# A mixer step reordered: scores of the next pair behind dec times x, the out product in the step after

## The diff under test

TensorE's step gets a new order. The scores of pair n+1 are made in step n, behind dec times x; the out product of pair n runs in step n+1, between projections B and X. y builds up in the second half of bank 3 instead of bank 4, and the increments of the state stand in 64 columns each. On VectorE the decay arguments, `wb_sum` and the low out weights of the next pair move ahead of the states, the halo's copy moves ahead of y, and the late modulation and gate pieces stand between y and `y_lo`; the gate row's matmul goes to bank 0 and its first piece is read ahead of y. On ScalarE the exponential of the next pair's decay stands behind `y_hi`.

```diff
@@ -681,11 +681,12 @@
                         half = slice(HD * a, HD * (a + 1))
                         ins = nc.scalar.activation(e_cum[j][half, :], cum_b[j][half, a, :], ACT.Exp, scale=-1.0)
                     ins.then_inc(ecum_ready, 1)
-                    decay(nxt)
                 act.wait_ge(y_ready, cur + 1)
                 since(act, out_psum, cur - 1)
                 since(act, ylo_ready, cur - 1)
                 nc.scalar.copy(y_hi[i][:], y_raw[i][:]).then_inc(yhi_ready, 1)
+                if nxt is not None:
+                    decay(nxt)
                 since(act, ystats_done, 2 * (cur - 1))
                 nc.scalar.activation(y_sq[i][:], y_raw[i][:], ACT.Square).then_inc(ysq_ready, 1)
                 if nxt is not None:
@@ -969,6 +970,11 @@
                             .then_inc(mixed_ready, 1)
                 if nxt is not None:
                     gamma_sum(nxt)
+                if nxt is not None:
+                    beta_sum(nxt)
+                    dve.wait_ge(cum_loaded[nxt % 2], cum_loads(nxt))
+                    decay_args(nxt, lambda a, part: cum_b[nxt % 2][:, a, part])
+                    out_low(nxt)
                 if cur is not None:
 
                     i = u % 2
@@ -982,7 +988,7 @@
                             before, decay = (state_in[half, u, half], end_decay[half, 2 * u + a:2 * u + a + 1]) if c == 0 else \
                                 (state[i][half, c - 1, half], e_cum[i][half, c * P - 1:c * P])
                             nc.vector.scalar_tensor_tensor(state[i][half, c, half], before, decay,
-                                                           ps[3][half, P * (c + 1) + HD * a:P * (c + 1) + HD * (a + 1)],
+                                                           ps[3][half, P + HD * c:P + HD * (c + 1)],
                                                            ALU.mult, ALU.add).then_inc(state_step, 1)
                 if nxt is None:
 
@@ -991,10 +997,10 @@
                         dve.wait_ge(wsums_psum, n + 1)
                         nc.vector.tensor_tensor(row[:], bank[:], gate_a[:], ALU.mult).then_inc(done, 1)
                 if nxt is not None:
-                    beta_sum(nxt)
-                    dve.wait_ge(cum_loaded[nxt % 2], cum_loads(nxt))
-                    decay_args(nxt, lambda a, part: cum_b[nxt % 2][:, a, part])
-                    out_low(nxt)
+                    halo_by_token(nxt)
+                if cur == GA_AT:
+                    dve.wait_ge(mod_psum, GA + 1)
+                    gate_part(0, gate_a, ps[0], 0)
                 if cur is not None:
                     i = u % 2
                     dve.wait_ge(y_psum, u + 1)
@@ -1003,25 +1009,22 @@
                     since(dve, ystats_done, 2 * (u - 1))
                     since(dve, ysq_ready, u - 1)
                     nc.vector.scalar_tensor_tensor(y_raw[i][:], xT[i][:], col[:, COL_SKIP + u:COL_SKIP + u + 1],
-                                                   ps[4][:, 0:OWN], ALU.mult, ALU.add).then_inc(y_skip, 1)
+                                                   ps[3][:, OWN:2 * OWN], ALU.mult, ALU.add).then_inc(y_skip, 1)
                     dve.wait_ge(y_skip, u + 1)
                     dve.wait_ge(gate_ready, u + 1)
                     nc.vector.scalar_tensor_tensor(y_raw[i][:], y_raw[i][:], 0.5, gate[i][:], ALU.mult, ALU.mult)\
                         .then_inc(y_ready, 1)
+                    if 1 <= u - GA_AT < KT:
+                        gate_part(u - GA_AT, gate_a, None, 0)
+                    if u < KT * (GB - GA):
+                        late_mod(GA + u // KT, u % KT)
                     dve.wait_ge(y_ready, u + 1)
                     dve.wait_ge(yhi_ready, u + 1)
                     since(dve, out_psum, u - 1)
                     nc.vector.tensor_tensor(y_lo[i][:], y_raw[i][:], y_hi[i][:].bitcast(F32), ALU.subtract)\
                         .then_inc(ylo_ready, 1)
                 if nxt is not None:
-                    halo_by_token(nxt)
                     gate_product(nxt)
-                if cur is not None and 0 <= cur - GA_AT < KT:
-                    if cur == GA_AT:
-                        dve.wait_ge(mod_psum, GA + 1)
-                    gate_part(cur - GA_AT, gate_a, ps[5], 0)
-                if cur is not None and cur < KT * (GB - GA):
-                    late_mod(GA + cur // KT, cur % KT)
 
             def carried():
                 for j in range(EARLIER):
@@ -1295,52 +1298,86 @@
                                                    skip_group_check=True)
                 return ins
 
+            def scores(n):
+
+                pe.wait_ge(cT_ready, n + 1)
+                since(pe, mixed_ready, 2 * n)
+                for c in range(OC):
+                    part = slice(c * P, (c + 1) * P)
+                    for a in range(2):
+                        head = slice(HD * a, HD * (a + 1))
+                        ins = nc.tensor.matmul(ps[4 + a][:, part], lhsT=bT[n % 2][head, part], rhs=cT[n % 2][head, part],
+                                               start=True, stop=True)
+                ins.then_inc(scores_psum, 1)
+
+            def out_product(n):
+
+                i, last = n % 2, n == PAIRS - 1
+                pe.wait_ge(yhi_ready, n + 1)
+                pe.wait_ge(ohi_ready, n + 1)
+                pe.wait_ge(olo_ready, n + 1)
+                if n == 0:
+                    pe.wait_ge(cols_ready, 2)
+                for c in range(OC):
+                    part = slice(c * P, (c + 1) * P)
+                    nc.tensor.matmul(ps[6 + c][:], lhsT=y_hi[i][:, part], rhs=o_hi[i][:], start=n == 0, stop=False)
+                    nc.tensor.matmul(ps[6 + c][:], lhsT=y_hi[i][:, part], rhs=o_lo[i][:], start=False, stop=False)
+                    if last and c == 0:
+                        pe.wait_ge(ysq_ready, PAIRS)
+                        y_means(None, y_sq[i], False).then_inc(ystat_psum, 1)
+                pe.wait_ge(ylo_ready, n + 1)
+                for c in range(OC):
+                    ins = nc.tensor.matmul(ps[6 + c][:], lhsT=y_lo[i][:, c * P:(c + 1) * P], rhs=o_hi[i][:],
+                                           start=False, stop=last)
+                ins.then_inc(out_psum, 1)
+
             def step(cur, nxt):
...
+                u, i = cur, cur % 2
+                chunks = [slice(c * P, (c + 1) * P) for c in range(OC)]
+                pe.wait_ge(xT_ready, u + 1)
+                pe.wait_ge(bT_ready, u + 1)
+
+                pe.wait_ge(xhalo_ready, u + 1)
+                pe.wait_ge(bhalo_ready, u + 1)
+                since(pe, y_skip, u)
+                for part in chunks:
+                    nc.tensor.transpose(ps[2][:, part], xT[i][:, part], ident[:])
+                nc.tensor.transpose(ps[3][:, 0:P], bT[i][:, 0:P], ident[:]).then_inc(tok_psum, 1)
+
+                if u == 0:
+                    pe.wait_ge(decay_arg, 1)
+                    pe.wait_ge(ecum_ready, 1)
+                    scores(0)
                 if nxt is not None:
                     since(pe, cT_ready, nxt)
+                    since(pe, gate_step, int(u > GA_AT))
                     project(B_, nxt, 0, bT_psum)
-                if cur is not None:
-
-                    pe.wait_ge(btok_ready, u + 1)
-                    pe.wait_ge(xtok_ready, u + 1)
-                    for c, (b, x_by) in enumerate(((b_halo[i][:], x_halo[i][:]), (b_tok[i][:], x_tok[i][:, 0, :]))):
-                        for a in range(2):
-                            head = slice(HD * a, HD * (a + 1))
-                            ins = nc.tensor.matmul(ps[3][head, P * (c + 1) + HD * a:P * (c + 1) + HD * (a + 1)],
-                                                   lhsT=b[:, head], rhs=x_by[:, head], start=True, stop=True)
-                    ins.then_inc(dstate_psum, 1)
-                    pe.wait_ge(mixed_ready, 2 * (u + 1))
-                    for c, part in enumerate(chunks):
-                        for a in range(2):
-                            head = slice(HD * a, HD * (a + 1))
-                            nc.tensor.matmul(ps[4][head, part], lhsT=x_tok[i][:, c, head], rhs=dec[i][:, a, part],
-                                             start=c == 0, stop=False, skip_group_check=True)
+                if u > 0:
+                    out_product(u - 1)
+                if nxt is not None:
+                    since(pe, gate_ready, nxt)
+                    project(X_, nxt, 1, xT_psum)
+                    pe.wait_ge(bT_ready, nxt + 1)
+                    project(C_, nxt, 0, cT_psum)
+
+                pe.wait_ge(btok_ready, u + 1)
+                pe.wait_ge(xtok_ready, u + 1)
+                pe.wait_ge(mixed_ready, 2 * (u + 1))
+                for c, part in enumerate(chunks):
+                    for a in range(2):
+                        head = slice(HD * a, HD * (a + 1))
+                        nc.tensor.matmul(ps[3][head, OWN + c * P:OWN + (c + 1) * P], lhsT=x_tok[i][:, c, head],
```

(38 more changed lines are left out.)

## The computation

```python
zxbca = x @ W_in.T                       # x_t, z_t, b_t, c_t: 32 heads of 64; a_log: one rate per head
decay = jnp.exp(-jnp.exp(a_log))
def step(states, inp):
    xt, bt, ct, dec = inp
    states = states * dec[:, :, None, None] + xt[..., None] * bt[:, :, None, :]
    yt = jnp.einsum('bhpn,bhn->bhp', states, ct) + xt * D
    return (states, yt)
...
y = y * jax.nn.silu(z_t)
y = (y - mu) * jax.lax.rsqrt(var + EPS) * gamma + beta
return y @ W_out.T
...
x = x + ga * attn(layernorm(x) * (1 + ca) + sa)
x = x + gb * ffn(layernorm(x) * (1 + cb) + sb)     # 512 -> 2048, gelu, -> 512
```

## Where the time went without the edit

| | before |
|---|---|
| median of 3 runs | 293.36 us (292.84 to 295.77) |
| the profiled execution | 293.98 us |
| its span, slowest core | 292.1 us (cores 286.7 to 292.1) |
| TensorE busy | 276.4 us (95%) |
| VectorE busy | 221.4 us (76%) |
| GpSimd busy | 169.6 us (58%) |
| ScalarE busy | 151.1 us (52%) |
| share of the chain that ended last | TensorE 81%, VectorE 10% |
| granted TensorE clock, 60 to 210 us | 1.00 |

### Profiler output for the unedited kernel

One profiled execution on the slowest core, in us unless ns is written; L12 is line 12 of the kernel. 1 busy time (PEld: TensorE's weight loads), 2 busy tenths in 40 slices (PEclk: granted clock), 3 DMA queues, 4 the chain that ended last, 5 costly groups with the idle time before them and its releaser, 6 DMA issues.

```text
span 292.1 us, 6218 instructions; the slowest of 8 cores (286.7 to 292.1 us)
## 1 busy us (share of the span) xinstructions
PE 276.4 (95%) x2097; PEld 248.8 (85%) x2097; DVE 221.4 (76%) x450; ACT 151.1 (52%) x332; POOL 169.6 (58%) x156
## 2 busy tenths in 40 slices
PE   7999999799999999999999999999999979999991
PEld 7899998598898898988988988989977968997970
DVE  5408389788998888898888799978986965675643
ACT  4404355465655556646745645566473257675520
POOL 6005369539659569578587596495787425535130
PEclk9855799799999999999999999999998699999998
DMA  6990286980553992734675425458415102566002
GB/s 145 245 343 37 16 246 239 203 267 26 203 153 67 162 345 73 215 113 105 190 250 139 165 81 191 162 135 126 128 67 145 40 34 61 163 202 151 1 3 79
DMA packets 14820, 41.75 MB, mean 143 GB/s; under 512 B 1792, under 2 KB 6080, under 8 KB 12352
## 3 DMA queue, kind: packets, MB, share of 16 engines
q1 hardware_dynamic: 14784, 41.30, 50.4%
HBM read 40.74 MB, written 0.56 MB: 141 GB/s over the span
## 4 chain that ended last, share of the span: by engine, by line
PE 81%; DVE 10%; issue 3%; DMA 2%; ACT 2%; SPq 0%; DVEq 0%; ACTq 0%
PE bank L1162 16%; PE bank L1164 14%; PE bank L1163 14%; PE bank L1322 3%; PE bank L1177 3%; PE bank L1395 3%; PE bank L1388 3%; PE bank L1514 2%; PE bank L1389 2%; PE bank L1342 2%; PE bank L1509 2%; PE bank L1511 2%; PE bank L1359 2%; PE bank L1335 2%; DMA xin<-x_dram 2%
## 5 line engine op out<-in xcount | busy, mean ns | idle before, releaser
L464 POOL TENSOR_TENSOR w_lo<-w_raw,w_hi 128x512 fp32r<-128x512 f32 x84 | 120.9, 1453 | 31.2 <-ACT w_hi L548 28.5
L1162 PE MATMUL bank<-hT_hi,w_hi 128*128 128x256 f32 x312 | 92.8, 297 | 0.0
L1164 PE MATMUL bank<-hT_hi,w_lo 128*128 128x256 f32 x312 | 88.4, 283 | 0.0
L1163 PE MATMUL bank<-hT_lo,w_hi 128*128 128x256 f32 x312 | 88.4, 283 | 0.0
L1162 PEld LDWEIGHTS bank<-hT_hi,w_hi 128*128 128x128 f32 x312 | 59.9, 192 | 5.0 <-issue 2.6
L548 ACT CAST w_hi<-w_raw 128x512 fp32r<-128x512 f32 x96 | 58.3, 620 | 5.9 <-DMA w_raw<-w_blocks_dram 4.3
L1163 PEld LDWEIGHTS bank<-hT_lo,w_hi 128*128 128x128 f32 x312 | 59.8, 192 | 0.6
L1164 PEld LDWEIGHTS bank<-hT_hi,w_lo 128*128 128x128 f32 x312 | 59.6, 191 | 0.0
L480 POOL TENSOR_TENSOR c_dec<-cT,e_cum 128x256 f32<-128x256 f32 x16 | 12.0, 749 | 44.3 <-ACT cT L622 40.6
L1014 DVE TENSOR_TENSOR y_lo<-y_raw,y_hi 128x256 fp32r<-128x256 f32 x16 | 19.3, 1205 | 12.7 <-ACT y_hi L688 12.7
L936 DVE SCALAR_TENSOR_TENSOR wb_sum<-o_raw,col,wb_sum 128x512 f32<-128x512 f32 x16 | 20.6, 1290 | 0.5
(11 more groups left out here) (188 smaller groups left out, 599.0 us busy)
## 6 DMA issues: line engine op xcount, KB each, us to landing
w_raw<-w_blocks_dram SPq DMA_DIRECT2D x15, 1024.0 KB, 6.4
w_raw<-w_blocks_dram SPq DMA_DIRECT2D x16, 512.0 KB, 4.7
o_raw<-w_out_dram SPq DMA_DIRECT2D x16, 256.0 KB, 4.1
w_mod_sb<-w_mod_dram SPq DMA_DIRECT2D x4, 1024.0 KB, 9.2
cum_b<-cum_rows_scratch SPq DMA_DIRECT2D x30, 128.0 KB, 7.6
w_mod_sb<-w_mod_dram SPq DMA_DIRECT2D x8, 256.0 KB, 9.0
w_raw<-w_blocks_dram SPq DMA_DIRECT2D x4, 256.0 KB, 9.6
xin<-x_dram SPq DMA_DIRECT2D x3, 256.0 KB, 5.5
```

The costliest lines, as they stand in the source:

```text
L464: nc.gpsimd.tensor_tensor(w_lo[m % 2][:, part], w_raw[m % 2][:, part], w_hi[m % 2][:, part].bitcast(F32), ALU.subtract).then_inc(wlo_pool, 1)
L1162: nc.tensor.matmul(bank, lhsT=hi_l, rhs=hi_r, start=start, stop=False)
L1163: nc.tensor.matmul(bank, lhsT=hi_l, rhs=lo_r, start=False, stop=False)
L1164: return nc.tensor.matmul(bank, lhsT=lo_l, rhs=hi_r, start=False, stop=stop)
```

## Expected

TensorE was taken to bound the mixer's steps, with no gain per step; 293.4 + 1.4 (step 11) + 0.5 (after the first step) - 0.5 (last step) gave about 294.8 us, 8 times in 10 between 290.8 and 298.5.

## Timing with the edit

Slower: a run takes 3.9% more time than it did.

The changed kernel takes 305.61 us (304.98 to 306.09, 4 runs) against 293.6 us before: a ratio of 1.0391, with a 95% interval of 1.0356 to 1.0425, so 12 us slower.

A forecast was written before the change was run, and what follows sets the result against it.

The forecast's parts named there:

- The work ahead of the states ends 0.7 us before TensorE needs them.: Mixer steps: VectorE's next-pair work, counted from the end of y, ends about 0.7 us before TensorE needs the states.
- The condition that was stated: The 0.7 us hold while the decay arguments fall where GpSimd waits for cT: four take 1.13 us there, not 4.79.
- No gain per step.: Mixer steps: TensorE is the bound and the change gives it no matmul less, so no gain per step.
- 1.4 us are lost at step 11: Step 11: y's skip term waits for the gate row's matmul and bank read; TensorE loses some 1.4 us in all.
- 0 to 1 us lost after the first step.: After step 0: the stall stands before y, about 3.3 us, with an out product still owed; 0 to 1 us lost.
- The 0.5 us that the sum took off for the last step: Last step: it trades waits of under 1 us; the sum subtracts 0.5 us.
- The way to a slower end: Decay arguments slide under GpSimd's work in two steps more, each losing about 3 us, which gives 300 us.

## Afterwards

### Why the prediction was wrong

The main cause: the changed kernel is bound by a closed round through VectorE, not by TensorE any more. y (TensorE's matmuls of the carried state with the decayed c) waits for the states, the states stand on VectorE behind the next pair's sums, decay arguments and low out weights, and these stand behind VectorE's work on the last y. That round lasts 11.95 us in most steps, where a step of the kernel before lasted 11.33 us; TensorE waited 9.6 us for the states. Two parts of the change overfill it: the exponential of the next decay behind y_hi, the high part of y (with it ahead of y_hi again, alone, the kernel took 297.0 us instead of 305.6) and the gate row's matmul, whose bank is read ahead of y's skip term, VectorE's first operation on y (with another bank and a later read alone, 300.3 us; 3.8 of these 5.3 us are seen in its own step). With both undone it took 292.5 us, against 293.6 before.

**"The work ahead of the states ends 0.7 us before TensorE needs them."** This is the step that failed. TensorE waited 0.73 us at the end of the round that the timeline shows. Two terms were wrong. The operations were taken over with the lengths that they had in their old places, 9.96 us of VectorE's time in a step; how 0.7 us follow from that was not worked out. But the same operations in new places meet GpSimd differently, and VectorE was busy for 11.06 us in the step: between 75 and 175 us the median of wg_sum (the first of the next pair's two sums) went from 0.92 to 1.87 us, of wb_sum (the second) from 1.34 to 1.78 and of o_lo (the low out weights) from 0.74 to 1.22, while y_lo, the low part of y (1.36 to 0.96), and the late modulation (1.18 to 0.74) gave only part of it back. And the wait for the gate's tanh, 0.56 us a step, was not in the sum: the exponential that the change puts behind y_hi on ScalarE delays it. The condition that was stated, that the decay arguments stay in GpSimd's pause, looked at one operation of four; in most steps they did stay there, at 1.13 us, and the step was too long all the same.

That GpSimd's work is what fills the round was shown by making its subtractions smaller, with a part of the product left out: the changed kernel then ran steps of 10.99 us and took 288.5 us, and the kernel before with the same cut 287.85 us. So the two were 0.7 us apart instead of 12, while the cut alone was worth 6 us even to the kernel before, mostly in its first step. VectorE then waited for TensorE ahead of the states, 7.0 us in nine steps or 0.8 us in each, which is near the 0.7 us of reserve that were forecast. The Trainium skill, page "SBUF — State Buffer", section "SBUF: two separate sides", states that VectorE and GpSimd share a pair of ports under an exclusive lock, which a VectorE operation takes when it has two SBUF inputs and a GpSimd operation reads SBUF beside it. The trace agrees as to which operations grow: wg_sum with two SBUF tensors takes 0.74 us in the kernel with small subtractions and 1.87 us in the changed one, while dec times scores, which has one input in PSUM, takes 0.41 us in both.

**"No gain per step."** Wrong as well, in the other direction. With the cut in both kernels the steps are 11.19 us in the old order and 10.99 in the new: TensorE's new order saves 0.2 us a step. The count of matmuls was right but does not show this: in the old order the scores follow the last transpose, and start 0.20 us behind it, in the new order a projection does, 0.03 us behind it. Most of this gain could not be collected, since VectorE's round was longer: with both parts undone the steps were 11.21 us, for 11.35 before.

**"1.4 us are lost at step 11"**, the step of the gate row's matmul. The transposes waited 1.3 us for the skip term there, so the term itself was well sized. But VectorE's delay did not end with it: 2.45 us of standing for the gate row's matmul went on around a round that had no reserve, the decay arguments slid under GpSimd's work (3.68 us), and the step from y to y became 15.77 us, 3.7 us more than before. With the row in other banks it was 11.94 us.

**"0 to 1 us lost after the first step."** Nothing was lost. The transposes of step 1 start at 54.49 us instead of 55.65. An out product of 1.4 us is still to do there, but the scores of the next pair, 0.65 us, are done already; by these figures some 0.4 us were gained (an estimate). The 0.5 us that the sum took off for the last step were given no working, and what that step cost or gave stays open. **The way to a slower end** that was named, decay arguments under GpSimd's work in two steps more, touched the right mechanism, operations made longer by their neighbour, but put it in single steps; it sat in nearly all of them, in other operations.

### What to carry to other kernels

When a change closes a round between two engines, add up the whole round on the slower-moving engine, with every wait on a third engine in it, and compare it with the step of the engine that bounds now; a reserve of 0.7 us in 11.3 is gone after three operations have grown by 0.4 to 1 us each. Do not carry an operation's length to a new place in the schedule: look which GpSimd instruction stands beside it there. And an instruction that moves on an engine at 50% (here an exponential of 0.6 us on ScalarE) still lengthens every step when the bounding round waits behind it.

### What the runs showed that was not expected

One VectorE instruction, wb_sum over 128x512 fp32, took 0.75 us with GpSimd's subtractions cut in the kernel before, 1.34 us in the kernel before as it was, and 1.78 us in the changed one; the instruction is the same, what GpSimd does beside it is not. GpSimd pays too: in the changed kernel one subtraction for w_lo took 1.28 us at 133.97 us and one 1.72 us at 144.82 us.

Undoing one 0.6 us instruction on ScalarE gave back 0.64 us in each step (11.86 to 11.22), more than the 0.56 us of waiting that it caused. The operations behind it moved to other places beside GpSimd: wg_sum and o_lo got shorter by 0.70 and 0.48 us, the decay arguments longer by 1.03.

A TensorE that is busy for 59.8 of 60 us can still be held up by another engine: with both parts undone the busy time shows no idle stretch, and only the start of y, 0.05 us behind the last state, and the waits of its weight load, 2.1 us in eight steps, show that VectorE sets the step.
